# Two layer normalisations moved into the steps of an attention stage, on one NeuronCore

## The chip, the cores and the metric

One core of a Trainium2 chip runs the whole kernel in one launch. The metric is device time in microseconds (us). TensorE (PE) multiplies matrices, VectorE (DVE), ScalarE (ACT) and GpSimd (POOL) do the elementwise work, and SyncE (SP) issues DMAs. Each engine works through its own list of instructions in order; semaphores tie the lists together.

## What is computed

Eight sequences of 512 tokens with 128 features, in float32. Four stages follow one another: a state-space scan (stage 0), two layers of windowed attention with a gated feed-forward network (stage 1), a second scan of another kind (stage 2) and a mixture of experts (stage 3). Between two stages stands

```
y  = stage(x_normed)
x  = x + layernorm(y)          # residual sum
x_normed = layernorm(x)        # input of the next stage
```

The change concerns this sandwich ahead of stage 1 and the one behind it. Each sequence is independent in it: both normalisations are over the 128 features of one token.

## The kernel before

A sequence is four tiles of 128 tokens; all eight are 32 tiles and lie in SBUF, in `x_tok` (the residual), `y_tok` and `xn_tok`.

Stages are blocks of instructions, one list for each engine. At a block's end all engines meet. Ahead of stage 1 there are, one behind the other: `stage0_output` (line 550; PE transposes the scan's output, ACT copies it to `y_tok`), `stage1_load` (SP issues eight weight loads), `normalize` (line 119) with the tag n1, a block of preparations (memsets, the mask in bf16, the rotary table, lines 700 to 711) and then the block of stage 1. Behind stage 1 stand `stage3_load` (small tables, 4 MB of expert weights, and a prefill of 5 MB in DRAM, `by_expert`), `normalize` with the tag n2, stage 2's own loads and preparations (lines 1254 to 1274), and stage 2.

`normalize` takes all 32 tiles in four groups. Per tile DVE runs a `bn_stats`; per group DVE makes mean and variance in six small operations (`moment_step`, line 98) and adds epsilon; POOL raises it to -1/2 (line 183) and multiplies it with the mean (line 185); ACT scales the tiles of y (line 193); DVE adds them to x (line 142), and the same follows for x, whose scaling ACT and DVE share (lines 199 and 176).

Stage 1 runs by steps. Its 64 units are tiles of 128 tokens: unit k is tile k % 4 of turn k // 4, and a turn is one sequence in one layer, so there are 16 turns. In step k every engine does its part of several units at once: TensorE in this order transposes the probabilities of unit k, multiplies them with the values (line 836), computes the scores of unit k+1 (line 791), transposes the queries and keys of unit k+2 (line 823) and projects unit k+3 (line 773). The feed-forward network of an earlier turn lies between. DVE takes the row maximum of the scores (line 1093), scales it (`nmax`, line 1095), normalises the output (line 1104), rotates queries and keys (lines 1068 to 1070) and sums squares (line 1076). ACT exponentiates (line 938), copies queries and keys, squares (line 924) and copies the transposed probabilities, `probT` (line 945), without which TensorE can't go on to line 836. POOL combines the rotated halves (lines 1023, 1026), scales the keys (`krn`, line 1032), takes the root for the feed-forward's own layer norm (line 1037) and adds its bias, once a turn in a step with k % 4 = 2 (line 1041). The order of the lists is written out by hand in the four loops over k.

In the step with k % 4 = 0 DVE ends with the sum of attention and residual (line 1109, `a_psF`). In the next step it takes the feed-forward's statistics. Chunks of the network's hidden layer are taken by DVE (line 1133) and ACT (line 981) in the steps 3 and 0 of a turn, and the gate function of ACT, with two table loads, stands at the end of step 0.

Stage 2 sends one DMA per sequence, `Cs`, from SP (line 1295), which TensorE waits for.

Of the kernel before, what the change touches and what calls it, by code (L numbers as in the profile page):

```python
# [14 lines left out]
F32 = mybir.dt.float32  # L15
# [103 lines left out]
def normalize(nc, tag, con, y, x, xn):  # L119

    GROUPS = 4
    G = NT // GROUPS
    ACT_TILES = 4
    with ExitStack() as ctx:
        sb = lambda n, s: ctx.enter_context(nc.sbuf_tensor(f"{tag}_{n}", s, F32))
        S = semaphores(nc, ctx, tag, "stats0 stats1 own0 own1 veps0 veps1 rstd0 rstd1 offset offset_y out added")
        parts = ([(0, y)] if y is not None else []) + ([(1, x)] if xn is not None else [])
        stats_of, own_of, veps, rstds = (S[2 * i:2 * i + 2] for i in range(4))  # L130
        stats = sb("stats", [P, 2, NT, 6])
        mean, diff, var, rstd = (sb(n, [P, 2, NT]) for n in ("mean", "diff", "var", "rstd"))
        offset, offset_y = sb("offset", [P, NT]), sb("offset_y", [P, NT])
        block = ctx.enter_context(nc.Block())
        group = lambda g: slice(g * G, (g + 1) * G)

        @block.vector
        def _(dve):
            def add(g):

                dve.wait_ge(S.out, g + 1)
                step(dve, dve.tensor_tensor(x[:, group(g), :], x[:, group(g), :], y[:, group(g), :], ALU.add), S.added, g + 1)

            def moment(i, g, n):

                a, s = own_of[i], g * MOMENTS
                if n == 0:
                    dve.wait_ge(stats_of[i], (g + 1) * G)
                if n > 2:
                    dve.wait_ge(a, s + (n - 2 if n < 5 else n))  # L150
                m = (mean[:, i, group(g)], diff[:, i, group(g)], var[:, i, group(g)])
                if n < MOMENTS:
                    moment_step(dve, n, stats[:, i, group(g), :], *m, -1).then_inc(a, 1)
                else:
                    dve.tensor_scalar(m[2], m[2], EPS, None, ALU.add).then_inc(veps[i], 1)

            for i, src in parts:
                for g in range(GROUPS + 1):
                    if g < GROUPS:
                        if i == 1 and y is not None:  # L160
                            add(g)
                        for j in range(G):
                            dve.bn_stats(stats[:, i, g * G + j, :], src[:, g * G + j, :]).then_inc(stats_of[i], 1)
                            if g > 0 and j <= MOMENTS:
                                moment(i, g - 1, j)
                    else:
                        for n in range(MOMENTS + 1):
                            moment(i, g - 1, n)
            if xn is None:
                for g in range(GROUPS):  # L170
                    add(g)
            else:
                for g in range(GROUPS):
                    dve.wait_ge(S.rstd1, g + 1)
                    for t in range(g * G + ACT_TILES, (g + 1) * G):
                        dve.tensor_scalar(xn[:, t, :], x[:, t, :], mean[:, 1, t:t + 1], rstd[:, 1, t:t + 1], ALU.add, ALU.mult)

        @block.gpsimd
        def _(pool):
            for i, src in parts:  # L180
                for g in range(GROUPS):
                    pool.wait_ge(veps[i], g + 1)
                    step(pool, pool.tensor_tensor(rstd[:, i, group(g)], var[:, i, group(g)], con["mhalf"][:, 0:G], ALU.pow),
                         rstds[i], g + 1)
                    pool.tensor_tensor((offset_y, offset)[i][:, group(g)], mean[:, i, group(g)], rstd[:, i, group(g)],
                                       ALU.mult).then_inc((S.offset_y, S.offset)[i], 1)

        @block.scalar
        def _(act):
            for g in range(GROUPS if y is not None else 0):  # L190
                act.wait_ge(S.offset_y, g + 1)
                for t in range(g * G, (g + 1) * G):
                    last = act.activation(y[:, t, :], y[:, t, :], ACT.Identity, bias=offset_y[:, t:t + 1], scale=rstd[:, 0, t:t + 1])
                last.then_inc(S.out, 1)
            for t in range(NT if xn is not None else 0):
                if t % G == 0:
                    act.wait_ge(S.offset, t // G + 1)
                if t % G < ACT_TILES:
                    act.activation(xn[:, t, :], x[:, t, :], ACT.Identity, bias=offset[:, t:t + 1], scale=rstd[:, 1, t:t + 1])
# [350 lines left out]
def stage0_output(nc, y, con, y_tok):  # L550

    with ExitStack() as ctx:
        S = semaphores(nc, ctx, "o0", "yt y_tok")
        ps = ctx.enter_context(nc.psum_tensor("o0_ps", [P, 2, SEQ], F32))
        block = ctx.enter_context(nc.Block())

# [102 lines left out]
def at_least(eng, sem, count):  # L659

    if count > 0:
        eng.wait_ge(sem, count)

def stage1(nc, z, con, w):

# [1482 lines left out]
```

## Time and profile before

| what | us |
|---|---|
| median of 3 runs (lowest, highest) | 1772.63 (1764.77, 1775.11) |
| the profiled execution | 1760.83 |
| its span | 1759.0 |
| `stage0_output` ends (ACT's last copy) | 334.15 |
| first matmul of stage 1 | 372.3 |
| last bias sum of stage 1 ends | 1237.76 |
| first matmul of stage 2 | 1279.65 |
| stage 3's first statistics | 1526.0 |

Over the span PE is busy 75%, DVE 67%, ACT 56% and POOL 40%. In these figures the pages average over stages: in stage 1 from 400 to 1150 us PE is busy about 90% at a granted clock of 1.00 (2.4 GHz), and from 334.15 to 372.27 it is not busy at all. A clock of 0.50 is 1.2 GHz. In the rows further down a line is one instruction or a run of equal ones: start, length, engine, line of the kernel, what it writes and reads, and in brackets how long the engine was idle before it and what ended that. A row without a bracket followed the one before it directly.

### The profile page before, as it was taken

What the parts mean: (1) busy time and instruction counts of PE and PEld (TensorE: products, weight loads), DVE (VectorE), ACT (ScalarE), POOL (GpSimd) and SP (SyncE); (2) the same over time, 40 slices, a digit from 0 to 9 for tenths busy, and PEclk for the clock granted to TensorE, in tenths of its full rate; (3) what the DMA queues carried; (4) which work ended last, traced back from release to release, by engine and by line L of the source; (5) the groups of instructions that cost most, each with busy time, mean ns of one, the idle gap of its engine ahead of it and who ended that gap; (6) DMA issues with size and microseconds to landing.
All of it is one profiled execution on the core that took longest, in us unless ns stands there. A gap on an engine that the chain in (4) does not pass through costs nothing. (4 is left out here: it accounts for less than half of the span.)

```text
span 1759.0 us, 30975 instructions
## 1 busy us (share of the span) xinstructions
PE 1313.6 (75%) x9787; PEld 887.7 (50%) x9851; DVE 1184.7 (67%) x3117; ACT 982.7 (56%) x2226; POOL 699.7 (40%) x746
## 2 busy tenths in 40 slices
PE   2377787538899988988899998874079999550984
PEld 1144444215566656566665665662046666340874
DVE  5788888467777767777777687742657878640674
ACT  4755555347676776676767666752425454540552
POOL 1367777533332333333332333310412223346465
PEclk9667767669999999999999999987579999855997
DMA  2000000201111101111111011100700000002320
GB/s 56 0 0 1 1 1 1 99 9 25 26 29 23 29 19 25 27 29 23 29 23 29 19 24 28 29 13 6 224 16 7 4 7 4 4 10 99 86 58 15
DMA packets 44496, 50.81 MB, mean 29 GB/s; under 512 B 21025, under 2 KB 32163, under 8 KB 44210
## 3 DMA queue, kind: packets, MB, share of 16 engines
q1 hardware_dynamic: 41554, 42.48, 9.6%
q0 software_dynamic: 2784, 6.35, 1.1%
q8 instruction: 83, 1.36, 0.3%
q14 instruction: 75, 0.61, 0.1%
HBM read 17.15 MB, written 11.97 MB: 17 GB/s over the span
## 5 line engine op out<-in xcount | busy, mean ns | idle before, releaser
L938 ACT ACTIVATE a_prob<-a_psS,a_nmax,a_rc 128x128 f32<-128x128 f32 x512 | 192.7, 457 | 122.3 <-DVE a_nmax L1095 120.1
L1023 POOL TENSOR_TENSOR a_qr<-a_cq,a_sq_rot 128x512 f32<-128x512 f32 x64 | 81.5, 1273 | 336.8 <-DVE a_sq_rot L1070 336.8
L773 PE MATMUL a_psA<-s_wqkv,a_hT 128*128 128x512 f32 x384 | 187.2, 625 | 18.1 <-issue 16.7
L1093 DVE TENSOR_REDUCE a_mraw<-a_psS 128x4 f32<-128x512 f32 x128 | 87.8, 686 | 101.1 <-PE a_psS L791 99.3
L773 PEld LDWEIGHTS a_psA<-s_wqkv,a_hT 128*128 128x128 f32 x384 | 70.4, 197 | 96.5 <-issue 94.7
L427 POOL TENSOR_TENSOR s_root<-s_ss,con_sb 128x4 f32<-128x4 f32 x104 | 104.7, 1007 | 32.3 <-DVE s_ss L384 28.5
L520 PE MATMUL s_psY<-s_hC,con_sb 128*128 128x320 f32 x208 | 111.8, 647 | 0.0
L1026 POOL TENSOR_TENSOR a_ck<-a_ck,a_sk_rot 128x512 f32<-128x512 f32 x64 | 81.7, 1277 | 74.6 <-DVE a_sk_rot L1070 74.6
L836 PE MATMUL a_psA<-a_v_skew,a_probT 128*64 128x65 f32 x1024 | 85.2, 226 | 30.6 <-issue 25.6
L867 PE MATMUL a_psT<-a_fnT,s_up 128*128 128x512 f32 x192 | 97.9, 634 | 12.5 <-issue 8.4
L474 ACT COPY s_Cs<-s_psC 128x320 f32<-128x320 f32 x104 | 44.3, 426 | 107.0 <-POOL s_hC L434 94.0
L1032 POOL TENSOR_TENSOR a_krn<-a_ck,a_rc 128x512 f32<-128x512 f32 x64 | 66.8, 1044 | 91.8 <-issue 77.8
L434 POOL TENSOR_TENSOR s_hC<-s_Cs,s_h 128x320 f32<-128x320 f32 x104 | 85.2, 823 | 32.6 <-DVE s_sq L379 31.7
L836 PEld LDWEIGHTS a_psA<-a_v_skew,a_probT 128*64 128x64 f32 x1024 | 69.2, 137 | 55.0 <-issue 54.4
L414 DVE TENSOR_TENSOR_SCAN s_h<-s_dA,s_dBx 128x352 f32<-128x352 f32 x104 | 93.2, 897 | 3.8 <-DVE s_dBx L409 0.2
L502 PE MATMUL s_psS<-s_sq,w_norm_ones 128*128 128x36 f32 x208 | 53.3, 348 | 52.7 <-DVE s_sq L379 52.3
L945 ACT COPY a_probT<-a_psS 128x512 f32<-128x512 f32 x128 | 69.7, 606 | 40.5 <-PE a_psS L808 40.3
L502 PEld LDWEIGHTS s_psS<-s_sq,w_norm_ones 128*128 128x128 f32 x208 | 43.4, 256 | 93.5 <-DVE s_sq L379 91.3
L1133 DVE TENSOR_SCALAR a_hid<-a_psT,s_up 128x512 f32<-128x512 f32 x48 | 36.0, 750 | 76.0 <-PE a_psT L867 76.0
L836 PE MATMUL a_psA<-a_v,a_probT 128*64 128x65 f32 x1024 | 86.9, 228 | 0.0
L1076 DVE TENSOR_REDUCE a_ss<-a_sq 128x8 f32<-128x512 f32 x128 | 81.2, 676 | 0.0
L924 ACT ACTIVATE a_sq<-a_psA 128x512 f32<-128x512 f32 x128 | 73.5, 633 | 9.0 <-PE a_psA L773 8.8
(295 smaller groups left out, 3746.4 us busy)
## 6 DMA issues: line engine op xcount, KB each, us to landing
a_v_skew<-a_v SPq DMA_DIRECT2D x112, 130.0 KB, 2.4
by_expert<-s_pad SPq DMA_DIRECT2D x1, 5050.5 KB, 29.7
e_blk<-by_expert SPq DMA_DIRECT2D x39, 129.5 KB, 2.1
s_wts<-ew SPq DMA_DIRECT2D x8, 515.0 KB, 7.7
a_ft<-y_tok SPq DMA_DIRECT2D x16, 128.0 KB
a_ft<-y_tok SPq DMA_DIRECT2D x16, 127.0 KB
s_wqkv<-wqkv SPq DMA_DIRECT2D x1, 1536.0 KB, 8.4
s_Cs<-s_xc SPq DMA_DIRECT2D x8, 128.0 KB, 2.2
```

The source lines that it names most:

```text
L414: step(dve, dve.tensor_tensor_scan(half(h[:, q, c, :], i), half(dA[:, c, :], i), half(dBx[:, q, c, :], i), 0.0, ALU.mult, ALU.add), S.h, m ...
L427: pool.tensor_tensor(root[:, i, :], ss[:, i, :], con["mhalf"][:, 0:HALF_B], ALU.pow).then_inc(S.root, 1)
L434: pool.tensor_tensor(by_chunk(hC[:, n, :]), by_chunk(Cs[:, n, :]), state_of(h[:, g % 2, :, :], n, 0), ALU.mult).then_inc(S.hC, 1)
L502: pe.matmul(psS[:, i, 0:(N + 1) * HALF_B], w["norm_ones"], flat(sq[:, i, :, :]), start=True, stop=True).then_inc(S.ones, 1)
L520: pe.matmul(psY[:, g % 2, 0:GW], con["ident"], hC[:, n, :], start=False, stop=n == N - 1).then_inc(S.Y, 1)
L773: pe.matmul(psA[:, i, :], h, w["wqkv"][:, layer(n), i, :], start=True, stop=True).then_inc(sem, 1)
L836: last = pe.matmul(psA[q:q + WINDOW, r, p * DV:(p + 1) * DV], probT[:, r, p, q:q + WINDOW], (v_skew, v)[half][:, j, 2 * p + r, :], start=T ...
L867: last = pe.matmul(psT[:, g, :], up_of(n)[:, first:first + P], fnT[:, :], start=True, stop=True)
L938: last = act.activation(prob[:, r, p, :], psS[:, r, p * P:(p + 1) * P], ACT.Exp, bias=nmax[:, r, p:p + 1], scale=rc[:, k % 4, h:h + 1])
L1023: pool.tensor_tensor(qr[:, :], cq[:, :], sq_rot[:, :], ALU.add).then_inc(S.qr, 1)
L1026: pool.tensor_tensor(ck[:, :], ck[:, :], sk_rot[:, :], ALU.add).then_inc(S.kr, 1)
L1093: step(dve, dve.tensor_reduce(mraw[:, r, :], psS[:, r, :].rearrange("p (h c) -> p h c", h=PAIRS), AX.X, ALU.max, negate=True), S.mraw, 2 * ...
```

## The change

`normalize` stays ahead of stage 0 alone. The two others are taken apart and put into the loops of stage 1, sequence by sequence. For the sequence e (0 to 7 ahead of the attention, 8 to 15 behind it) the parts stand at the end of four steps in a row, i = 0 to 3: DVE's statistics of y at i = 0; POOL's power and product and ACT's scaling of y, four activations, at i = 1; POOL's residual sum (it was DVE's) and DVE's statistics of x at i = 2; POOL's power and product and ACT's scaling of x at i = 3 (DVE did half of this scaling). The first step is 4(e-2) for e below 8 and 4(e+3) otherwise. So sequence 0 takes steps -8 to -5 and sequence 1 steps -4 to -1, ahead of the first unit; 2 to 7 lie in steps 0 to 23, 8 to 12 in steps 44 to 63, 13 and 14 in 64 to 71, and 15 in 72 to 75, behind everything else. One set of small buffers serves all of them, so the statistics of one wait for the product of the one before.

The weights of stage 1 are issued by SP inside `stage0_output`, those of stage 2 at the end of stage 1's own list, those of stage 3 inside stage 2, one expert behind each sequence's `Cs`, with the prefill behind the second. The separate blocks of loads and preparations are gone; mask and rotary table are made by POOL in step -7, the second layer's table in step 0.

```diff
-        with nc.Block() as block:
-            @block.vector
-            def _(dve):
...
-                dve.wait_ge(w["S"].load, w["loads"] * 16)
-                dve.tensor_copy(w["mask"][:, :, :, :], spread(w["mask_f"][:, :, :], 2, PAIRS)).then_inc(P_, 1)
...
+        NORMS, EARLY, LATE = 2 * BATCH, -2 * TILES, UNITS + 3 * TILES
+        at_step = lambda e, i: (TILES * (e - 2) if e < BATCH else TILES * (e + 3)) + i
+        norms_at = lambda k, i: [e for e in range(NORMS) if at_step(e, i) == k]
...
+            def scale_rows(f, dst, src, sem):
+                act.wait_ge(S.noff, f + 1)
+                for j in range(TILES):
+                    last = act.activation(dst[:, j, :], src[:, j, :], ACT.Identity, bias=noff[:, j:j + 1], scale=nrstd[:, j:j + 1])
+                last.then_inc(sem, 1)
...
+                for e in norms_at(k, 1):
+                    scale_rows(2 * e, rows(e), rows(e), S.ny)
+                for e in norms_at(k, 3):
+                    scale_rows(2 * e + 1, of_seq(z if e < BATCH else xn, e), of_seq(x, e), S.nx)
...
+            def inverse_deviation(f):
+                e, second = divmod(f, 2)
+                pool.wait_ge(S.nveps, f + 1)
+                at_least(pool, (S.nx, S.ny)[second], e + second)
+                step(pool, pool.tensor_tensor(nrstd[:, :], nvar[:, :], con["mhalf"][:, 0:TILES], ALU.pow), S.nrs, f + 1)
+                pool.tensor_tensor(noff[:, :], nmean[:, :], nrstd[:, :], ALU.mult).then_inc(S.noff, 1)
+
+            def add_residual(e):
+                pool.wait_ge(S.ny, e + 1)
+                pool.tensor_tensor(of_seq(x, e), of_seq(x, e), rows(e), ALU.add).then_inc(S.nadd, 1)
+
+            for k in range(EARLY, LATE):
                 n, j = divmod(k, TILES)
                 if is_unit(k + 2):
                     scale_k(k + 2)
+                for e in norms_at(k, 2):
+                    add_residual(e)
+                for e in norms_at(k, 1):
+                    inverse_deviation(2 * e)
+                for e in norms_at(k, 3):
+                    inverse_deviation(2 * e + 1)
+                if k == EARLY + 1:
+                    w["prepare"](pool, con)
+                if k == 0:
+                    w["rotary_table"](pool, 1)
                 if j == 2 and is_turn(n - 2):
                     add_b2(n - 2)
...
+            def row_statistics(f, src):
+                own_n.start(f)
+                at_least(dve, S.noff, f)
+                for j in range(TILES):
+                    dve.bn_stats(nstats[:, j, :], src[:, j, :]).then_inc(S.nbn, 1)
+                dve.wait_ge(S.nbn, (f + 1) * TILES)
+                for i in range(MOMENTS):
+                    own_n(moment_step(dve, i, nstats, nmean[:, :], ndiff[:, :], nvar[:, :], -1))
+                dve.tensor_scalar(nvar[:, :], nvar[:, :], EPS, None, ALU.add).then_inc(S.nveps, 1)
+                own_n.end()
...
+                for e in norms_at(k, 0):
+                    output_statistics(e)
+                if k == EARLY:
+                    edges()
+                for e in norms_at(k, 2):
+                    residual_statistics(e)
...
+                sp.dma_start(Cs[:, b % 2, :], xc[SSTATE:P, b % 2, BC, :]).then_inc(S.C, 16)
+                loads(sp, b)
```

## Rows read from the trace of the kernel before

**Rows 1.** Windows, one turn: us, busy PE, PEld, DVE, ACT, POOL, PEclk, DMA, GB/s.
```profile
600.26:650.65 50.39, 45.39 (x443) 30.78 (x446) 36.86 (x86) 35.35 (x78) 16.59 (x15) 1.00 0.12 25
```

**Rows 2.** Timeline, ahead of stage 1: last copy, first load, first matmul.
```profile
333.08 1.07 ACT L567 COPY y_tok<-o_ps 128x512 f32 x2 [0.35 <-PE o_ps L91]
...
335.21 0.33 SPq L654 DMA_DIRECT2D s_rot_base<-rot_base  x1
...
372.30 1.09 PE L759 MATMUL a_psF<-con_sb,y_tok 128*128 128x128 f32 x4 [38.87 <-PEq L698]
```

**Rows 3.** Timeline, behind stage 1: last bias sum, first matmul of stage 2.
```profile
1236.50 1.26 POOL L1041 TENSOR_TENSOR y_tok<-y_tok,s_b 128x512 f32<-128x512 f32 x1 [26.12 <-DVE y_tok L1109]
...
1279.65 1.09 PE L1302 MATMUL s_psA<-con_sb,xn_tok 128*128 128x128 f32 x4 [43.95 <-PEq L1254]
```

**Rows 4.** Timeline, the pieces of one sequence's norm: statistics, power, product, scaling.
```profile
1205.78 0.87 DVE L1115 BATCH_NORM_STATS2 a_fstats<-a_ft 128x6 f32<-128x128 f32 x4 [9.39 <-DMA a_ft<-y_tok]
...
1208.13 1.02 POOL L1037 TENSOR_TENSOR a_frstd<-a_frstd,con_sb 128x4 f32<-128x4 f32 x1 [34.72 <-DVE a_frstd L1118]
...
344.90 0.20 POOL L185 TENSOR_TENSOR n_offset_y<-n_mean,n_rstd 128x8 f32<-128x8 f32 x1
...
357.82 1.65 ACT L199 ACTIVATE y_tok<-x_tok,n_offset,n_rstd 128x128 f32<-128x128 f32 x4 [0.26 <-POOL n_offset L185]
```

**Rows 5.** Timeline of DVE in one turn: its waits in steps 1 and 3.
```profile
605.89 0.69 DVE L1093 TENSOR_REDUCE a_mraw<-a_psS 128x4 f32<-128x512 f32 x1 [4.96 <-PE a_psS L791]
...
628.07 0.75 DVE L1133 TENSOR_SCALAR a_hid<-a_psT,s_up 128x512 f32<-128x512 f32 x1 [1.64 <-PE a_psT L867]
629.54 0.69 DVE L1093 TENSOR_REDUCE a_mraw<-a_psS 128x4 f32<-128x512 f32 x1 [0.73 <-PE a_psS L791]
```

**Rows 6.** Timeline, the same turn: ACT's copies of probT, and TensorE's instructions.
```profile
614.45 1.07 ACT L945 COPY a_probT<-a_psS 128x512 f32<-128x512 f32 x2 [2.38 <-PE a_psS L808]
...
637.40 1.06 ACT L945 COPY a_probT<-a_psS 128x512 f32<-128x512 f32 x2
...
625.43 0.24 PE L836 MATMUL a_psA<-a_v_skew,a_probT 128*64 128x65 f32 x1 [0.78 <-issue]
...
631.41 2.81 PE L773 MATMUL a_psA<-s_wqkv,a_hT 128*128 128x512 f32 x6 [0.28 <-issue]
...
638.18 0.24 PE L836 MATMUL a_psA<-a_v_skew,a_probT 128*64 128x65 f32 x1
```

**Rows 7.** Timeline, steps 2 and 3 of the turn: POOL's krn, DVE's nmax.
```profile
617.89 1.04 POOL L1032 TENSOR_TENSOR a_krn<-a_ck,a_rc 128x512 f32<-128x512 f32 x1
...
618.27 0.68 DVE L1095 TENSOR_TENSOR a_nmax<-a_mraw,a_rc 128x4 f32<-128x4 f32 x1
...
620.42 0.16 DVE L1095 TENSOR_TENSOR a_nmax<-a_mraw,a_rc 128x4 f32<-128x4 f32 x1
...
627.05 1.04 POOL L1032 TENSOR_TENSOR a_krn<-a_ck,a_rc 128x512 f32<-128x512 f32 x1 [0.67 <-POOL a_ck L1026]
```

**Rows 8.** Timeline, steps -1 to 1 and later, no feed-forward yet: DVE and ACT.
```profile
393.70 0.69 DVE L1093 TENSOR_REDUCE a_mraw<-a_psS 128x4 f32<-128x512 f32 x1
...
414.36 0.69 DVE L1093 TENSOR_REDUCE a_mraw<-a_psS 128x4 f32<-128x512 f32 x1 [1.33 <-PE a_psS L791]
...
423.41 0.69 DVE L1093 TENSOR_REDUCE a_mraw<-a_psS 128x4 f32<-128x512 f32 x1 [0.65 <-PE a_psS L791]
...
420.26 1.13 ACT L945 COPY a_probT<-a_psS 128x512 f32<-128x512 f32 x2
```

**Rows 9.** Timeline of TensorE around its longer waits.
```profile
467.36 0.66 PE L823 MATMUL a_psT<-con_sb,a_krn 128*128 128x128 f32 x4 [2.56 <-POOL a_krn L1032]
467.85 4.44 PE L773 MATMUL a_psA<-s_wqkv,a_hT 128*128 128x512 f32 x6
...
1196.45 2.94 PE L880 MATMUL a_psT<-s_w,a_hid 128*128 128x128 f32 x24 [2.45 <-DVE a_hid L1138]
```

**Rows 10.** DMA issues of the page: KB each, us to landing.
```profile
by_expert<-s_pad SPq DMA_DIRECT2D x1, 5050.5 KB, 29.7
```

More of the change, by code:

```diff
@@ L126, in normalize @@
     with ExitStack() as ctx:
[L127 to L133, printed above, removed]
+        sb = lambda n, s: ctx.enter_context(nc.sbuf_tensor(f"n0_{n}", s, F32))
+        S = semaphores(nc, ctx, "n0", "stats own veps rstd offset")
+        stats = sb("stats", [P, NT, 6])
+        mean, diff, var, rstd, offset = (sb(n, [P, NT]) for n in ("mean", "diff", "var", "rstd", "offset"))
         block = ctx.enter_context(nc.Block())
@@ L138, in _, with moment @@
         def _(dve):
[L139 to L146, printed above, removed]
+            def moment(g, n):
+                s = g * MOMENTS
                 if n == 0:
-                    dve.wait_ge(stats_of[i], (g + 1) * G)
+                    dve.wait_ge(S.stats, (g + 1) * G)
@@ L154, in moment @@
                 else:
-                    dve.tensor_scalar(m[2], m[2], EPS, None, ALU.add).then_inc(veps[i], 1)
-            for i, src in parts:
-                for g in range(GROUPS + 1):
+                    dve.tensor_scalar(m[2], m[2], EPS, None, ALU.add).then_inc(S.veps, 1)
+            for g in range(GROUPS + 1):
+                for j in range(G if g < GROUPS else MOMENTS + 1):
                     if g < GROUPS:
[L160 to L176, printed above, removed]
+                        dve.bn_stats(stats[:, g * G + j, :], x[:, g * G + j, :]).then_inc(S.stats, 1)
@@ L188, in _ @@
         @block.scalar
         def _(act):
[L190 to L199, printed above, removed]
+            for g in range(GROUPS):
+                act.wait_ge(S.offset, g + 1)
+                for t in range(g * G, g * G + ACT_TILES):
+                    act.activation(xn[:, t, :], x[:, t, :], ACT.Identity, bias=offset[:, t:t + 1], scale=rstd[:, t:t + 1])
@@ L547, in _, with stage0_output @@
                 sum_state(LAST, n)
-def stage0_output(nc, y, con, y_tok):
+def stage0_output(nc, y, con, y_tok, loads):
     with ExitStack() as ctx:
@@ L555, in stage0_output, with _ @@
         block = ctx.enter_context(nc.Block())
+        @block.sync
+        def _(sp):
+            loads(sp)
         @block.tensor
@@ L1131, in value_chunk @@
                 dve.wait_ge(S.up, n * KH + c + 1)
+                if n == 0 and c == 0:
+                    dve.wait_ge(w["S"].rest, w["rest"])
                 at_least(dve, S.down, n)
@@ L1390, in project_out @@
                 last.then_inc(S.out, 1)
+            pe.wait_ge(w["S"].load, w["loads"] * 16)
+            pe.wait_ge(S.own, 5)
             for k in steps:
@@ L1465, in _ @@
             load_functions()
+            act.wait_ge(w["S"].load, w["loads"] * 16)
+            act.activation(A[:, :], Alog, ACT.Exp).then_inc(S.prep, 1)
+            act.wait_ge(S.own, 5)
             for k in steps:
@@ L1745, in _ @@
             second_variance(GROUPS - 1)
+            dve.wait_ge(w["S"].small, 16)
+            dve.tensor_copy(rows[:, :, C_ID], w["ids"]).then_inc(w["S"].ids, 1)
             own = Order(dve, S.own)
```

203 lines of the change are left out of this document (110 added, 93 removed).

## The prediction

> **What bounds the kernel now.** I read the page's slices first: TensorE's busy share is 9 in most slices of stage 1 and near zero around 334 to 372 us and 1238 to 1280 us. The windows view of one turn of the attention gives 45.4 us busy of 50.4 us at full clock [rows 1]: here TensorE is the bound, and what makes it wait is paid in full. The timeline then gives the two gaps. From the last copy of `stage0_output`, 334.15 us, to stage 1's first matmul at 372.30 us TensorE does nothing for 38.1 us [rows 2]; from the last bias sum, 1237.76 us, to stage 2's first matmul at 1279.65 us, 41.9 us [rows 3]. Together 80.0 us, 4.5% of the span, and the change works on these. Last I read each engine's timeline over one turn, to see where the moved work lands.
>
> **Removed: the gaps.** One sequence's norm is, by its pieces, 2.3 us of statistics on DVE (four `bn_stats`, six small operations, epsilon: 1205.78 to 1208.1 us), 1.02 + 0.20 us on POOL, call it 1.25 with the handover, and 1.65 us on ACT [rows 4]. The residual sum on POOL is 1.27 us, as the equally large bias sum [rows 3].
>
> Ahead of stage 1 only sequence 0 is left. The block can start where the loads start now, at about 335.3 us (1.06 us after the copy, rows 2). Statistics 2.3 and POOL 1.25 end at 338.9 us. Then POOL makes table, mask and bf16 identity before it comes to the residual sum. No row has these on POOL; by size the table is two products of 512 columns, 2.5 us at the 1.27 us of the bias sum, the mask's 1024 columns lie between nothing and another 2.5 us. I take 4.6 us with the identity (bounds 2.5 and 5.5). ACT's scaling of y fits beside it. Sum 1.27, statistics 2.3, POOL 1.25, ACT 1.65 and handovers of 0.2 follow: the first transpose at 350.2 us instead of 372.3. Gain 22.1 us, bounds 21 and 24. SP's eight loads are now issued while TensorE transposes the scan's output; nothing there waits for SP.
>
> Behind stage 1 only sequence 15 is left, with one step of sequence 14: its statistics of x stand on DVE behind the last sum, which the bias sum follows at 1236.50 us [rows 3]; 2.3 us, and some of it held by the bias sum as below, make 1239.0; POOL's 1.25 gives 1240.3, and only then sequence 15 may use the buffers. Its chain is 2.3 + 1.25 + 1.65 + 1.27 + 2.3 + 1.25 + 1.65 = 11.7 us, 12.1 with handovers: 1252.4 us. The block's end costs 1.06 us ahead of stage 1 [rows 2], I take 1.5, and stage 2's first matmul waits for five small DVE operations, about 1.0 us, its weights having landed long before: 1254.9 instead of 1279.65 us. Gain 24.7 us, bounds 22 and 27. Both gains: 46.8 us.
>
> **Added: work in the steps.** I go through a turn with the feed-forward network, sequences 4 to 7 and 8 to 11.
> - Step 0, DVE, statistics of y, 2.3 us: they stand ahead of a wait of 4.96 us [rows 5]. Hidden. Cover gone, up to 2.3 us.
> - Step 1, ACT, scaling of y, 1.55 us net: ahead of a wait of 2.38 us [rows 6]. Hidden. POOL's power falls in an idle time too.
> - Step 2, POOL, residual sum, 1.27 us. It pushes the bias sum back by as much, to 1 us beyond 620.42 us. DVE's second `nmax` stands there. The first one took 0.68 us, not 0.16, and ended with POOL's `krn` at 618.95 us [rows 7]: the small DVE product waited for the running POOL product. So the second ends at 621.45 instead of 620.58 us, and the exponentials behind it with it. ACT runs without a pause from there to `probT`, for which TensorE waits already [rows 6] (625.43 us). Cost 0.9 us; bounds 0 and 1.3.
> - Step 2, DVE, statistics of x, 2.3 us from 626.43 us (628.07 less its wait): ahead of waits of 1.64 and 0.73 us with 0.75 us of work between [rows 5], so alone they'd cost nothing. But `krn` of the next unit runs on POOL from 627.05 to 628.09 us [rows 7], and the moments are DVE products from SBUF like `nmax`. Held as `nmax` was [rows 7], they end at 629.4, and the row maximum starts 0.6 us late; the output it precedes releases TensorE's projection directly, which has only a short wait before it [rows 6] (631.41 us). Cost 0.6 us; bounds 0 and 1.2.
> - Step 3, ACT, scaling of x: it stands at the end of the step, directly ahead of the `probT` copies at 637.40 us, which follow without a pause, and TensorE uses the first of them at 638.18 us, 0.2 us after it ends [rows 6]. Cost 1.55 less 0.1: 1.45 us; bounds 1.0 and 1.65.
>
> The Trainium skill, SBUF — State Buffer, section "SBUF: two separate sides", says of the pair of ports that VectorE and GpSimd share that whoever starts first has it for a whole instruction, also against a VectorE operation with two SBUF inputs. The `nmax` rows agree; for the moments no row of this trace shows it, and without the rule's hold that item would be 0 instead of 0.6 us.
>
> That is 2.95 us a sequence. Nothing behind it takes it back, since every wait downstream starts from TensorE. Eight such sequences: 23.6 us, bounds 8 and 33.
>
> Sequence 2 lies in turn 0, where ACT and DVE have less slack: statistics of 2.3 us against waits of 1.33 and 0.65 us [rows 8], plus a hold by `krn`: 1.2 and 1.9 us; scaling twice straight ahead of `probT` copies without a pause [rows 8] (420.26 us): 1.55 each. Sum 6.2 us. Sequence 1 puts statistics of x (2.9 with the hold) straight ahead of the first row maximum, which has no wait [rows 8] (393.70 us), and a scaling ahead of the first `probT`: 4.4, less a little idle, 4.0 us. Sequence 3: its scaling of y falls before the 2.56 us wait of TensorE [rows 9] and goes into it; the other items are 0.5 to 1.0 and 1.45 us, and if this wait gets shorter TensorE keeps its clock there and wins up to 1.6 us: 1.8 us. Sequences 12 to 14 lie in the thin end of stage 1: 0. Sum of the added work: 23.6 + 6.2 + 4.0 + 1.8 = 35.6 us.
>
> The loads of stage 3 now go out in stage 2 behind `Cs`. The prefill took 29.7 us to land, behind 4 MB of weights [rows 10]; a sequence of stage 2 takes (1526 - 1280) / 8 = 31 us or a little less between, so the next `Cs` finds the queue about empty: 0, bounds 0 and 5 us.
>
> **Sum.** 1760.8 - 46.8 + 35.6 = 1749.6 us for an execution like the profiled one. The median of the runs lies 11.8 us above that execution; I move it by the same 11.2 us: 1772.6 - 11.2 = 1761.4, say 1761 us.
>
> **Rivals.**
> 1. The cover is better than I think: TensorE's list has other work to run, and ACT's delays in steps 2 and 3 reach it only in part. For it: POOL and ACT are idle 67% and 30% of a turn [rows 1]. Against it: the `probT` copies run on ACT without a pause, and TensorE's order is fixed. With a third of the losses left, 12 us: 1772.6 - 46.8 + 12 = 1738 us.
> 3. The gains are eaten by other things in the transitions: the prefill does hold back a `Cs` (5 us), POOL's preparations take longer, statistics of 14 and 15 queue up. 10 us less gain: 1771 us, no change that can be told.
> 4. The change doesn't do what it says, if the compiled order puts the norms elsewhere: the lists are written by hand, so I give it nothing.
>
> **How the numbers follow.** Forecast 0.55 (own range 1752 to 1770), rival 1 0.20, rival 2 0.10, rival 3 0.15. A measurement can tell about 0.5% from no change, 8.9 us: below 1763.8 is faster, above 1781.5 slower. The forecast gives 0.36 to faster and 0.16 to same and the rest to slower, rival 1 all to faster, rival 3 mostly to same, rival 2 to slower: 0.56, 0.31, 0.13. The range 1737 to 1780 leaves out part of rivals 1 and 2.
>
> **What would show it.** Right: first matmul of stage 1 at about 350 us; stage 2's some 17 us behind the last bias sum instead of 41.9; turns 2 to 5 and 11 to 14 about 53 us long, turns 6 to 10 still 50.4 us; waits of about 1.5 us before line 836 in step 0, and a second `nmax` of about 1 us in step 2. Wrong: turns that stay at 50.4 us throughout (rival 1), projections of 4.4 us inside the turns (rival 2), a wait of TensorE for `Cs` in stage 2 (rival 3).

## The result, and the profile after

| us | before | after | predicted |
|---|---|---|---|
| median of the runs on the same chip | 1768.70 (4 runs) | 1750.06 (4 runs, 1745.64 to 1750.70) | 1761, range 1737 to 1780 |
| profiled execution | 1760.83 | 1745.64 | 1749.6 |
| its span | 1759.0 | 1743.8 | |
| stage 1's first matmul behind the last copy ahead of it | 38.15 | 14.67 | 16.1 |
| stage 1, from there to the end of the last bias sum | 865.46 | 895.62 | 901.1 |
| stage 2's first matmul behind the last bias sum | 41.89 | 17.41 | 17.2 |
| from there to the end of the span | 479.35 | 483.20 | 479.35 |

The ratio of the runs is 0.9893, with a 95% interval of 0.9865 to 0.9922: faster by 1.07%. The time lies in the stated range, though not in the 1752 to 1770 us that the prediction gave its own forecast, and the sign is the forecast one. The profiled execution came out 4 us under the sum. The medians differ by 18.6 us where 11.2 were forecast. All 15.2 us between the two spans are in the table: 1.25 us in stage 0, 23.5 and 24.5 out of the gaps, less 30.2 in stage 1 and 3.85 behind it.

The timeline of the changed kernel at both gaps answers [rows 2, 3]: the last copy ahead of stage 1, what GpSimd does behind it, the first matmul; the last bias sum, stage 2's first matmul.

```profile
331.83 1.07 ACT L543 COPY y_tok<-o_ps 128x512 f32 x2 [0.35 <-PE o_ps L91]
...
337.21 2.35 POOL L633 TENSOR_TENSOR s_rot_tab<-s_rot_base,s_qk_gain 128x1024 f32<-128x1024 f32 x1
339.49 1.05 POOL L639 CAST s_mask<-s_mask_f 128x1024 bf16<-128x1024 f32 x1
340.48 0.30 POOL L640 CAST s_ident<-con_sb 128x128 bf16<-128x128 f32 x1
...
347.57 1.09 PE L739 MATMUL a_psF<-con_sb,y_tok 128*128 128x128 f32 x4 [15.38 <-ACT y_tok L980]
...
1241.93 1.26 POOL L1042 TENSOR_TENSOR y_tok<-y_tok,s_b 128x512 f32<-128x512 f32 x1 [3.27 <-DVE y_tok L1134]
...
1260.60 1.09 PE L1353 MATMUL s_psA<-con_sb,xn_tok 128*128 128x128 f32 x4 [19.47 <-DVE s_diagD L1654]
```

One turn of the attention with the feed-forward network in the changed kernel, the windows view (columns as in [rows 1]):

```profile
644.88:697.99 53.11, 45.65 (x446) 30.79 (x445) 42.09 (x108) 38.42 (x86) 20.23 (x20) 1.00 0.11 24
```

TensorE's busy time is what it was (45.4 before), the clock is full, and the turn is 2.7 us longer: the loss is all waiting. DVE has 5.2 us more work in this turn, ScalarE 3.1, GpSimd 3.6. The timeline of that turn shows which of it reaches TensorE, in order of time:

```profile
650.59 0.69 DVE L1118 TENSOR_REDUCE a_mraw<-a_psS 128x4 f32<-128x512 f32 x1 [2.84 <-PE a_psS L775]
...
656.67 1.64 ACT L980 ACTIVATE y_tok<-y_tok,a_noff,a_nrstd 128x128 f32<-128x128 f32 x4
659.14 1.07 ACT L932 COPY a_probT<-a_psS 128x512 f32<-128x512 f32 x2 [0.84 <-PE a_psS L792]
...
663.59 1.27 POOL L1053 TENSOR_TENSOR x_tok<-x_tok,y_tok 128x512 f32<-128x512 f32 x1
664.82 1.27 POOL L1042 TENSOR_TENSOR y_tok<-y_tok,s_b 128x512 f32<-128x512 f32 x1
665.12 0.98 DVE L1120 TENSOR_TENSOR a_nmax<-a_mraw,a_rc 128x4 f32<-128x4 f32 x1
...
668.22 0.63 PE L839 MATMUL a_psT<-con_sb,a_fn 128*128 128x128 f32 x4 [0.81 <-issue]
...
672.57 1.04 POOL L1031 TENSOR_TENSOR a_krn<-a_ck,a_rc 128x512 f32<-128x512 f32 x1 [0.66 <-POOL a_ck L1025]
672.75 0.88 DVE L102 TENSOR_TENSOR a_nmean<-a_nstats 128x4 f32<-128x4 f32 x1
...
677.27 2.81 PE L755 MATMUL a_psA<-s_wqkv,a_hT 128*128 128x512 f32 x6 [0.63 <-issue]
...
683.26 1.64 ACT L980 ACTIVATE y_tok<-x_tok,a_noff,a_nrstd 128x128 f32<-128x128 f32 x4
684.79 1.05 ACT L932 COPY a_probT<-a_psS 128x512 f32<-128x512 f32 x2
685.57 0.24 PE L820 MATMUL a_psA<-a_v_skew,a_probT 128*64 128x65 f32 x1 [1.63 <-issue]
```

The first three lines are the hidden part: the statistics of y went into DVE's wait, 2.84 us of 4.96 are left [rows 5], and the scaling of y into ScalarE's, 0.84 of 2.38 [rows 6]. The other three places cost: the bias sum, pushed back, runs from 664.82 to 666.09 us and the small product beside it takes 0.98 us (0.16 before, [rows 7]); the first product of the moments takes 0.88 us beside `krn`; and the scaling of x stands straight ahead of the `probT` copy, for which TensorE now waits 1.63 us where it had no wait [rows 6]. Turns 2 to 5 took 53.1, 53.4, 53.1 and 53.1 us and turns 11 to 14 took 53.1, 53.1, 53.5 and 53.2; these eight, with a whole normalisation in each, are called full turns below. Those between took 50.5 to 50.6.

### The profile page after: what moved, and what is told of

Its sections match the earlier page's. It is cut to its first block and busy times, and to the rows that moved or that the text cites. A ratio compares the mean times of both kernels' runs of the same rounds, so it can differ in the third digit from the quotient of the medians.

```text
span 1743.8 us, 31200 instructions
## 1 busy us (share of the span) xinstructions
PE 1320.5 (76%) x9851; PEld 889.4 (51%) x9851; DVE 1207.6 (69%) x3185; ACT 993.6 (57%) x2258; POOL 731.8 (42%) x798
## 5 line engine op out<-in xcount | busy, mean ns | idle before, releaser
L820 PE MATMUL a_psA<-a_v_skew,a_probT 128*64 128x65 f32 x1024 | 85.2, 226 | 51.6 <-issue 49.6
L399 POOL TENSOR_TENSOR s_root<-s_ss,con_sb 128x4 f32<-128x4 f32 x104 | 104.8, 1008 | 31.1 <-DVE s_ss L356 27.3
L474 PE MATMUL s_psS<-s_sq,w_norm_ones 128*128 128x36 f32 x208 | 53.5, 349 | 51.0 <-DVE s_sq L351 50.8
L932 ACT COPY a_probT<-a_psS 128x512 f32<-128x512 f32 x128 | 69.5, 605 | 24.5 <-PE a_psS L792 24.4
```

The costliest lines, as they stand in the source:

```text
L399: pool.tensor_tensor(root[:, i, :], ss[:, i, :], con["mhalf"][:, 0:HALF_B], ALU.pow).then_inc(S.root, 1)
L474: pe.matmul(psS[:, i, 0:(N + 1) * HALF_B], w["norm_ones"], flat(sq[:, i, :, :]), start=True, stop=True).then_inc(S.ones, 1)
L820: last = pe.matmul(psA[q:q + WINDOW, r, p * DV:(p + 1) * DV], probT[:, r, p, q:q + WINDOW], (v_skew, v)[half][:, j, 2 * p + r, :], start=T ...
```

## The experiments

Times are medians; the ratio is to the kernel before, run on the same chip in the same rounds (medians of 1766 to 1767 us). Turn lengths are the distances between DVE's sums of the attention's output.

**The loads without the norms.** The kernel as changed, but the old `normalize` stands as a block ahead of stage 1 and of stage 2, and stage 1's steps hold no norm:

```diff
-        NORMS, EARLY, LATE = 2 * BATCH, -2 * TILES, UNITS + 3 * TILES
+        NORMS, EARLY, LATE = 0, -TILES, UNITS + 2 * TILES
...
+            normalize_whole(nc, "n1", con, y_tok, x_tok, y_tok)
             stage1(nc, y_tok, con, w1, x_tok, xn_tok, w2["issue"])
+        normalize_whole(nc, "n2", con, y_tok, x_tok, xn_tok)
```

> Only the loads are as in the changed kernel (inside stage 0's output, stage 1 and stage 2, with the preparation inside the stages); the normalisations are whole blocks between the stages, as before, and stage 1's steps hold nothing of them. Theory: of the 48 us that the change takes out of the two gaps, a good part is not the normalisation but the load blocks, the landing of the weights and DVE's preparation. Ahead of stage 1 that is DVE's 3.3 us for mask, identity and table behind the norm (368.0 to 372.2 us) and one block of 1.5 to 3 us; behind it the block of stage 3's loads (its row statistics began 7.8 us after the last bias sum) and the 6.4 us for which stage 2's first matmul waited for weights. Sum 14 to 17 us, less 0.8 for the loads inside stage 2. The turns are back at 50.4. So the kernel takes some 1753, about as much as the changed one: the normalisation inside the steps gives 31 us in the gaps and takes 30 in the turns. Rival (the gaps are the norm's alone, the loads were hidden by it): 1768 less 3, 1765, or with all of the old gap's 80 us still there but 5.

Measured: 1747.66 us (1743.76 to 1748.92), ratio 0.9897 [0.9859, 0.9935]. That is the gain of the whole change (0.9893 above; the intervals overlap, and the two were not run in the same rounds), and a little more than I had expected of it. The timeline of this kernel, the same four events as above:

```profile
332.37 1.07 ACT L571 COPY y_tok<-o_ps 128x512 f32 x2 [0.35 <-PE o_ps L91]
...
363.65 1.11 PE L765 MATMUL a_psF<-con_sb,y_tok 128*128 128x128 f32 x4 [30.93 <-DVE a_v_skew L1218]
...
1222.19 1.26 POOL L1068 TENSOR_TENSOR y_tok<-y_tok,s_b 128x512 f32<-128x512 f32 x1 [24.12 <-DVE y_tok L1160]
...
1254.59 1.09 PE L1379 MATMUL s_psA<-con_sb,xn_tok 128*128 128x128 f32 x4 [33.20 <-DVE s_diagD L1680]
```

The gaps are 30.2 and 31.1 us, 7.9 and 10.8 less than before. So of the 48.0 us that the change took out of the gaps, 18.7 come from the loads and preparations put inside blocks and 29.3 from the norms, and the norms give those back in stage 1's steps: 30.2 us against the kernel before, 35.8 against this profile. These two kernels have the same steps in stage 1. That this one takes 5.7 us less there lies in the last turn and behind it, where TensorE's granted clock was 1.00 and 0.75, for 0.87 and 0.69 in the kernel before. Its windows line for a turn is that of [rows 1] again:

```profile
643.31:693.69 50.38, 45.42 (x443) 30.82 (x446) 36.87 (x87) 35.31 (x78) 16.60 (x15) 1.00 0.11 25
```

**One move at a time.** Three places cost; each piece of work is moved to where it could be hidden, for sequences 3 to 12, which cover all eight full turns.

The scaling of x, from behind step 3 to the next step 0, right behind ScalarE's gate chunk there (`calm_at` holds the other sequences):

```diff
+                for e in busy_at(k, 4):
+                    scale_rows(2 * e + 1, of_seq(z if e < BATCH else xn, e), of_seq(x, e), S.nx)
...
-                for e in norms_at(k, 3):
+                for e in calm_at(k, 3):
                     scale_rows(2 * e + 1, of_seq(z if e < BATCH else xn, e), of_seq(x, e), S.nx)
```

> The ScalarE scaling that makes the next stage's input (1.64 us for four tiles) is moved, for sequences 3 to 12, from the end of step 3, where it stands ahead of the copies of the transposed probabilities, to the middle of the following step 0, right behind the gate chunk, where ScalarE of the changed kernel waited 1.72 us for the negated maximum. Theory: in the changed kernel the scaling at the old place holds TensorE's first output matmul by 1.63 us in each of the eight full turns, so each of these turns falls from about 53.1 to 51.6 us, the 1.63 us wait before line 820 in step 3 is gone, and the kernel takes about 12 us less: some 1738 against 1750. Rival A (the turn is bound by the total work of ScalarE or DVE, and a hole filled at one place opens at another): turns stay at 53.1 and the time at 1750. Rival B (the new place is too tight, and the scaling now holds the exponentials of step 0): turns of about 53, with the wait before line 820 moved one step on.

Measured: 1736.87 us (1733.98 to 1746.14), ratio 0.9821 [0.9758, 0.9884]; full turns of 51.6 us, 1.49 less than 53.1. ScalarE's timeline shows the new place, between a gate and exponentials that it hardly delays:

```profile
683.70 0.69 ACT L973 ACTIVATE a_gl<-a_psT,s_up 128x512 f32<-128x512 f32 x1 [1.50 <-PE a_psT L856]
684.28 1.64 ACT L983 ACTIVATE y_tok<-x_tok,a_noff,a_nrstd 128x128 f32<-128x128 f32 x4
686.10 1.51 ACT L928 ACTIVATE a_prob<-a_psS,a_nmax,a_rc 128x128 f32<-128x128 f32 x4 [0.18 <-DVE a_nmax L1125]
```

GpSimd's residual sum, from step 2 ahead of the bias sum to the end of step 1:

```diff
-                for e in norms_at(k, 2):
+                for e in calm_at(k, 2):
                     add_residual(e)
...
                     combine(k + 3)
+                for e in busy_at(k, 1):
+                    add_residual(e)
```

> GpSimd's residual sum (1.27 us) is moved, for sequences 3 to 12, from between the key scaling and the bias sum of step 2 to the end of step 1, where GpSimd of the changed kernel stood idle from 659.31 to 661.60 us and its input was ready at 658.31. Theory: at the old place it pushes the bias sum onto DVE's second negated maximum (0.98 us against 0.27), and that holds ScalarE's second exponentials by 0.94 us and TensorE's transposes at line 839 by 0.81; with the sum moved the second maximum is at its short time again, the wait before line 839 is gone, and the eight full turns fall by 0.7 to 0.9 us each: 6 to 7 us of the kernel, some 1743. Rival (the hold is covered, since other waits of TensorE in step 2 and 3 take it up): turns stay at 53.1 and the time at 1750, though the maximum is short again.

Measured: 1743.85 us (1743.52 to 1748.68), ratio 0.9869 [0.9804, 0.9934]; full turns of 52.5 us, 0.60 less, a little under the 0.7 to 0.9 of the theory. The rows, GpSimd and DVE, and TensorE:

```profile
659.08 1.27 POOL L1056 TENSOR_TENSOR x_tok<-x_tok,y_tok 128x512 f32<-128x512 f32 x1
659.97 0.41 DVE L102 TENSOR_TENSOR a_fmean<-a_fstats 128x4 f32<-128x4 f32 x1
...
663.65 1.27 POOL L1045 TENSOR_TENSOR y_tok<-y_tok,s_b 128x512 f32<-128x512 f32 x1
663.75 0.66 PE L810 MATMUL a_psT<-con_sb,a_krn 128*128 128x128 f32 x4 [0.54 <-POOL a_krn L1034]
...
665.19 0.16 DVE L1125 TENSOR_TENSOR a_nmax<-a_mraw,a_rc 128x4 f32<-128x4 f32 x1
```

The second maximum is at 0.16 us again. But at its new place the sum holds another small product, the mean of the feed-forward's own norm (0.41 us for 0.17), and TensorE waits 0.54 us for `krn` where it waits 0.29 in the kernel with the scaling moved. The sum on GpSimd has been at two places now. At the first it pushed another sum onto a product of DVE, at the second it met one itself.

Both, with DVE's second statistics moved from step 2 to step 3:

```diff
-                for e in norms_at(k, 2):
+                for e in calm_at(k, 2) + busy_at(k, 3):
                     residual_statistics(e)
```

> Both moves of the two kernels before it, and DVE's second row statistics (of the residual sum, 3.0 us with its moments) moved from the end of step 2 to the end of step 3, ahead of the 3.74 us in which DVE waits for the value chunk; GpSimd's root of it follows in step 0. Theory: the three costs are additive and all of them come from the place of an instruction and none from its work, so the full turns come back to the 50.4 us that they took before the change, and the kernel takes 8 x 2.7 = 21 us less than the changed one, about 1729. Rival (the statistics' later end makes ScalarE's scaling in step 0 late and holds the exponentials): turns of 51 to 52 us and about 1738. Rival (costs are of work, not of place): 53 us turns and 1750.

Measured: 1739.70 us (1739.35 to 1744.73), ratio 0.9847 [0.9782, 0.9912]; most full turns 51.6 us. The first rival took place. ScalarE's timeline in step 0:

```profile
686.53 1.65 ACT L983 ACTIVATE y_tok<-x_tok,a_noff,a_nrstd 128x128 f32<-128x128 f32 x4 [1.39 <-POOL a_noff L1054]
688.08 2.86 ACT L928 ACTIVATE a_prob<-a_psS,a_nmax,a_rc 128x128 f32<-128x128 f32 x8
```

The offset comes 1.39 us too late for the scaling, DVE's maximum was there at 686.82 us, and the exponentials start at 688.08, 1.3 us late. That eats what the two further moves were to give: the turn is as long as with the scaling moved alone. One product of the moments was held by `krn` at the new place too (0.90 us for 0.17).

Two of the eight full turns took 53.2 and 53.0 us, and there TensorE's clock fell. The windows line of the first:

```profile
538.64:591.87 53.23, 47.26 (x444) 31.86 (x444) 41.79 (x109) 38.26 (x86) 20.22 (x20) 0.97 0.11 24
```

The clock was at its lower level from 542.3 us on, for 3.4 us, behind TensorE's waits of 1.03 us (ended at 539.57) and 1.08 us (ended at 541.28). The same pair of waits stands in six other turns with no fall behind it. So what the prediction's second rival feared does happen, at about its price of 1.6 us a fall and with waits shorter than those it named, but seldom.

The first two moves together, statistics left in step 2, and sequences 1 and 2 moved too (`busy = lambda e: 1 <= e < NORMS - 3`):

> The two single moves together, the scaling for the next stage in step 0 behind the gate chunk and the residual sum at the end of step 1, now for sequences 1 to 12; the statistics stay at the end of step 2. Theory: the two gains were 1.49 and 0.60 us a turn and touch different waits, so they add: full turns of 51.0 us (53.1 less 2.1), the 0.6 us that stay being the statistics of DVE held by the key scaling; with sequences 1 and 2 moved too, the stretch to the first output of attention falls by 2 to 4 us. Against the changed kernel 17 to 20 us less: 1730 to 1733. Rival (as with the three moves together, one delay takes the place of another): turns of 51.6, 1738.

Measured: 1730.10 us (1729.76 to 1734.90), ratio 0.9804 [0.9764, 0.9844]; full turns of 51.0 us (53.11 less 1.49 and 0.60 is 51.02), and the stretch from stage 1's first matmul to the first sum of attention took 84.9 us, 2.4 less than the 87.3 of the changed kernel (84.2 and 88.3 in later profiles of the two). The two moves add.

**Who makes the residual sum.** DVE in place of GpSimd, for all sequences, everything else as in the changed kernel:

```diff
             def residual_statistics(e):
-                dve.wait_ge(S.nadd, e + 1)
+                dve.wait_ge(S.ny, e + 1)
+                step(dve, dve.tensor_tensor(of_seq(x, e), of_seq(x, e), rows(e), ALU.add), S.nadd, e + 1)
```

> The residual sum made by DVE (128x512, about 0.69 us as its other sums of this size) in the place where DVE waited for it, ahead of its second row statistics, and not by GpSimd. Theory: the bias sum is no longer pushed onto DVE's second negated maximum, which gives the 0.60 us of the moved sum back; DVE's step 2 grows by 0.69 us, which stands ahead of a row maximum with a wait before it that is used up already by the statistics, so 0.5 to 0.7 us is lost there: full turns stay within 0.2 us of 53.1. At both ends of stage 1 the chain of one sequence is shorter by the 1.27 us less 0.69 and a handover, 0.7 us each. Time 1749 within 3. Rival (DVE is the engine with the least room, and what GpSimd took off it matters): turns of 53.8 or more and 1755.

Measured: 1746.63 us (1743.53 to 1752.36), ratio 0.9888 [0.9847, 0.9930]; full turns of 52.3 us, 0.81 less than with GpSimd, and the gap behind stage 1 is 16.8 us for 17.4. I had expected no change of the turn, but the sum's own time costs nothing here. The rows of DVE and GpSimd in step 2 say why:

```profile
672.59 0.69 DVE L1179 TENSOR_TENSOR x_tok<-x_tok,y_tok 128x512 f32<-128x512 f32 x1
673.31 0.87 DVE L1165 BATCH_NORM_STATS2 a_nstats<-x_tok 128x6 f32<-128x128 f32 x4
673.31 1.04 POOL L1031 TENSOR_TENSOR a_krn<-a_ck,a_rc 128x512 f32<-128x512 f32 x1 [0.67 <-POOL a_ck L1025]
674.21 0.17 DVE L102 TENSOR_TENSOR a_nmean<-a_nstats 128x4 f32<-128x4 f32 x1
```

`krn` runs beside the four `bn_stats`, which it does not hold, and is about done when the products come: the 0.7 us that DVE spent held by `krn` are now spent on the sum. The statistics end at the same time as before.

With the scaling moved as well, for sequences 1 to 12, in the same rounds as the version with both moves and the changed kernel itself:

> The residual sum on DVE, ahead of its second statistics, and the scaling for the next stage in step 0 behind the gate chunk for sequences 1 to 12. Theory: with the sum off GpSimd neither the bias sum nor the feed-forward's own moments are held (0.81 us a turn in the kernel with the sum on DVE alone, not the 0.60 of the moved sum), and the 0.69 us of the sum itself cost nothing, for the key scaling that held the statistics' first product by 0.7 us has ended when they come to it. So full turns are 52.30 less 1.49, 50.8 us, against 51.0 with both moves on GpSimd, and the chain behind stage 1 is 0.6 us shorter: 2.5 us less than that kernel, some 1727.5. Rival (DVE has no room once the scaling is no longer the longest wait of step 3): turns of 51.3 and 1732.

> The kernel with both moves on GpSimd once more, beside the one with the sum on DVE on the same chip. Theory: 1730, full turns of 51.0 us, ratio to the kernel before 0.980. Rival: the 1730 was the draw of the clock's falls in stage 2 (each 3 us, none to five in a profile so far), and the ratio comes back to 0.985.

> The changed kernel itself, unedited, in the same rounds as the two versions above, so that the three are compared on one chip. Theory: 1750, some 20 us above the version with both moves (eight turns of 2.1 us less, and 2.4 us ahead of the first output). Rival: within 15 us of it.

Measured: 1727.79 us (1724.12 to 1733.77), ratio 0.9778 [0.9742, 0.9814]; 1729.55 us, 0.9787 [0.9751, 0.9824]; 1748.08 us, 0.9884 [0.9851, 0.9918]. Full turns of 50.8, 51.0 and 53.1 us. The first beats the changed kernel by 20 us and the kernel before by 39. Between the two versions only the turns tell a difference, since the intervals overlap.

**The loads of stage 3 in a block of their own**, ahead of stage 2:

```diff
+        with nc.Block() as block:
+            @block.sync
+            def _(sp):
+                for e in range(EXPERTS):
+                    w3["issue"](sp, e)
-        stage2(nc, xn_tok, y_tok, con, w2, w3["issue"])
+        stage2(nc, xn_tok, y_tok, con, w2, lambda sp, b: None)
```

> Stage 3's loads and the prefill of its table are issued in a block of their own ahead of stage 2, as in the kernel before, and not inside stage 2. From the first matmul of stage 2 to the end the changed kernel took 483.2 us and the one before 479.35. Theory: this difference of 3.85 us is the phase of TensorE's granted clock, which fell once in the middle of stage 2 in each execution and at other places in stages 3 and 4, and not the loads; so the kernel takes about the time of the changed one, 1750 within 4, or up to 2 us more for the block's own start and end. Rival: the transfers of stage 2 (the copies of C among the 160 GB/s of the prefill) are held by the loads inside it, and putting these ahead gives the 3.85 us back: 1746, with the first unit of sequence 3 closed 2.9 us earlier against stage 2's first matmul.

Measured: 1768.70 us (1765.25 to 1779.88), ratio 1.0026 [0.9991, 1.0061]: all of the gain was gone. My expectation forgot what a block waits for. SyncE's timeline of this kernel:

```profile
1263.18 0.39 SPq L1728 DMA_DIRECT2D by_expert<-s_pad  x1
1263.62 17.62 SPq L1729 DMA_DIRECT2D s_wts<-ew  x7
```

The 5 MB prefill is issued in 0.39 us, but the seven weight loads behind it take 17.6 to issue, the first of them 12.9. SyncE can't leave the block until then, and at a block's end all engines wait for each other. Stage 2's first matmul came 38.8 us behind the last bias sum. So the prefill was put last, as it had been before the change:

> Stage 3's loads in a block of their own ahead of stage 2 once more, but with the prefill behind the eight expert loads, as in the kernel before, and not as the fourth of them. Theory: in the kernel with these loads ahead the last issue of SyncE took 12.9 us behind the prefill's packets and so held the end of the block and all engines: stage 2's first matmul came 38.8 us behind the last bias sum instead of 17.4. With the prefill last the issues take 5 us together, and the gap is 17.4 + 6 = 23 to 24 us; the kernel takes about 1755. Rival (a block of loads costs 20 us wherever its parts stand, for its landing is awaited): the gap stays at 38 us and the time at 1768.

Measured: 1759.86 us (1756.83 to 1770.02), ratio 0.9968 [0.9945, 0.9992]; the gap is 23.8 us.

```profile
1262.79 4.31 SPq L1730 DMA_DIRECT2D s_wts<-ew  x8
1267.14 0.44 SPq L1728 DMA_DIRECT2D by_expert<-s_pad  x1
```

The block costs 6.4 us with the prefill last and 21.4 with it behind the first of the eight weight loads. In the changed kernel the same stall is there, and nobody waits for it, since the next copy of C is issued 28 us later:

```profile
1307.53 0.58 SPq L1728 DMA_DIRECT2D by_expert<-s_pad  x1
1308.15 12.01 SPq L1729 DMA_DIRECT2D s_wts<-ew  x1
1336.44 0.47 SPq L1345 DMA_DIRECT2D s_Cs<-s_xc  x1
```

**The 3.85 us behind stage 1.** Counted from stage 2's first matmul, each unit from the fifth to the last closed (its last operation on DVE ended) 0.7 to 0.8 us earlier in the kernel with the loads ahead than in the changed one, with no further step where the seven later loads go out. My expectation was wrong in that the clock fell once in mid-stage; it fell three times or more in each profile. It differs early in the stage: in the changed kernel it is at the lower level for about 3 us at 52 us into the stage, in the other one it stays there as much longer at about 20 us. TensorE's waits ahead of the fall at 52 us are 0.64 and 1.18 us in both kernels; whether the prefill, which runs there in the one, has a part in where the clock falls can't be told from this.

The larger steps between executions are falls of the clock too. One and the same product of the changed kernel, first at the lower level and then at the full one:

```profile
1371.34 1.11 PE L1413 MATMUL s_psS<-s_Xs,s_Btok 128*64 128x256 f32 x2
...
1380.43 0.65 PE L1413 MATMUL s_psS<-s_Xs,s_Btok 128*64 128x256 f32 x2
```

This stretch lasted 6.8 us and cost 2.7 to 3.0. It came at the twelfth unit in the changed kernel and at the 24th in a second profile of the same kernel, as in those with the sum earlier, with three moves and with both. In the profiled execution of the moved scaling there were more of them: it took 1746.14 us where the median of that kernel is 1736.87, and its stage 2 is 12 us longer than the changed kernel's, with no instruction of the stage edited.

Against the kernel before, the changed one is 0.8 us late from the fifth to the eleventh unit and 3.8 us late from the thirteenth to the 27th. At the 28th the kernel before has a fall of its own, and the last unit closes 247.47 us into the stage for 245.30. So 2.2 of the 3.85 us lie in stage 2, the balance of falls at different places. The other 1.7 us lie in stages 3 and 4, and their cause stays open. From stage 2's first matmul to the end the kernel before took 479.35 us and the twelve other profiles 482.2 to 494.4, also the two with the loads ahead (482.2 and 486.7); the loads inside stage 2 are not what sets it apart.

## Why the prediction was right, and where it was not

- **First transpose at 350.2 us, gain 22.1.** Measured 347.57, and behind the last copy 14.67 us for the 16.05 predicted, a gain of 23.5. Stage 0 itself ended 1.25 us earlier. GpSimd's preparation, put at 4.6 us by size, took 2.35 + 1.05 + 0.30, 3.5 us from 337.21 to the residual sum at 340.72; that is 1.1 of the 1.4 us. Within the bounds.
- **Seventeen us behind the last bias sum, gain 24.7.** Measured 17.4, gain 24.5.
- **Hidden at nothing:** statistics of y in step 0, scaling of y in step 1. Right, with 2.84 and 0.84 us of cover left.
- **Scaling of x, 1.45 us.** Its move gave 1.49.
- **Residual sum on GpSimd, 0.9 us.** The mechanism was as told, the product held to the bias sum's end; its size is 0.81 us, by the version without the sum on GpSimd.
- **Statistics of x, 0.6 us.** What is left of the full turn in the version with the sum on DVE is 50.81 less the 50.43 without norms: 0.38 us. The product was held 0.7 us in the changed kernel as predicted, and TensorE's wait before the projection is 0.63 us for 0.28, so about half of the hold reached it. In the version with the sum on DVE the sum stands in the place of the hold, and no run has the statistics without either.
- The third is taken as the rest, so the three make up 53.11 less 50.43, 2.68 us; the prediction had 2.95. That the first two add is measured: 53.11 less 1.49 and 0.81 is 50.81, the turn with both.
- **Stage 1 in sum, 35.6 us.** Measured 30.2, in the bounds and the largest error of the sum. Eight turns cost 22.0 for 23.6. Up to the first sum of attention it was 9.4 for 10.2, the next turn 1.2 for 1.8. Of the other 2.4 us, 2.1 are the clock: the last turn took 36.1 us for 38.3, at a granted clock of 0.95 for 0.87. TensorE's down projection there took 4.39 us against 5.43 behind the same wait of 3.58 us. The prediction had no term for such a change. The length of this turn follows the clock in all profiles: 34.6 us at 1.00, 36.0 to 36.2 at 0.95, 37.4 to 37.6 at 0.91, 38.3 to 38.7 at 0.87. Sequences 12 to 14 were put at 0, and no row shows a cost: the 34.6 us stand in the kernel without norms and in the one with the sum on DVE and the scaling moved.
- **Loads inside stage 2, 0 us.** Right to within the 0.8 us above, which can't be told from the clock.
- **From the profiled execution to the median.** This step missed most: 1749.6 became 1761 by adding the 11.8 us that the shown median stood above its own profile. The kernel before has since run 1766 to 1769 in the median, and the changed kernel's median lay 4.4 us above its profile, in the later profile 2.8 us below it. The offset goes with the clock that one execution is granted and does not carry over: in one set of runs the kernel before took 1760.30 us at a granted clock of 0.874 and 1775.66 at 0.860.
- **Rivals.** Cover better than thought (1738): no, the turns did not stay at 50.4. Gains eaten in the transitions (1771): no. The clock (1787): not in the full turns of this profile. TensorE's wait of 1.63 us recurs in all eight and that of 1.08 in most turns, and no projection in turns 1 to 14 took more than 2.82 us (2.81 at full clock). Once the clock did fall as the rival had it, in turn 0, where a wait had grown to 2.3 us, and the price was 1.7 us, near the 1.6 named there:

```profile
417.83 4.51 PE L755 MATMUL a_psA<-s_wqkv,a_hT 128*128 128x512 f32 x6 [2.32 <-issue]
```

The prediction cited a warning of the Trainium skill, TensorE: Matmul & The Clock Gate, section "HAM oscillation", that recurring gaps cost the clock in each iteration. In the changed kernel's full turns it didn't come true. In the kernel with three moves the clock fell in two of eight full turns behind waits of 1.03 and 1.08 us. In turn 0 and behind it a wait costs the clock in one execution and not in the next: two other waits of 2.3 us in this kernel (ended at 402.10 and 447.60 us) had no fall behind them, and both had one in its second profile. Neither of its two profiles shows a fall in the full turns.

What the prediction did not see is the split of its largest term. It wrote "Removed: the gaps" and worked out the gaps' new length from the norm's chain, which came out within 1.5 us; but it never asked what the gaps would be with the loads moved alone. That kernel runs in 1747.66 us. The norms inside the steps, for which most of the change was written, moved 29 us from the gaps into stage 1 and gained nothing that the runs can tell until the residual sum and one scaling stood elsewhere.

## What to carry to other kernels

Where a change has two parts, price each part alone: a sum that comes out right can still hide that one part pays for the other. Work that is moved under a busy loop is free where its engine already waits longer than the work takes, so list each engine's waits over one turn with their lengths and put each moved instruction, whole, ahead of one of them; here the place was worth 20 us and what no move removed is 0.4 us a turn. And a load belongs inside a block whose other engines have work, with the largest transfer last on its queue.

## What the runs showed of the hardware

- A GpSimd product holds a small DVE product of two SBUF operands until it ends (0.16 to 0.98, 0.17 to 0.88, 0.17 to 0.41 us in three places), but not `bn_stats`, which took its usual 0.87 us for four with `krn` running from its first to beyond its last (673.31 us above). The Trainium skill, SBUF — State Buffer, section "SBUF: two separate sides", ties the lock to DVE operations with two SBUF inputs or in a two-port mode; the rows agree, now also for the moments, for which the trace before had no row. By this a slower engine's sum can be dearer than DVE's own: 1.27 us on GpSimd cost 0.81 us a turn, 0.69 on DVE, in the place of a hold of 0.7, cost none.
- The first weight load of 515 KB issued behind a prefill of 5 MB on SyncE's queue holds SyncE at the issue for 12.0 and 12.9 us in two kernels, though the prefill itself is issued in 0.4 to 0.6 us. With the prefill behind them eight such loads take 4.3 us.
- TensorE's clock falls in stage 2 at places that differ between executions of the same instructions (at the twelfth unit in one profile of the changed kernel, at the 24th in the other), three times ahead of the stage's last unit in some profiles and six times in another; one fall of 6.8 us costs 2.7 to 3.0 us. In stage 1 too the same wait of 2.3 us was followed by a fall in one profile and not in the other. Differences of this size between two single profiles say nothing about an edit. The lengths of turns 1 to 14, which mostly agree within 0.2 us between profiles of kernels with the same steps there, do.
